# Attention weights of the output stage placed in PSUM instead of SBUF

## The diff under test

The weights of an image are no longer a tensor in SBUF but 112 columns of a PSUM tensor, cpre, whose first 384 columns hold constants that are turned at the start of the phase. ScalarE writes them there, and both VectorE multiplications read them there; their other operands and results stay in SBUF.

```diff
@@ -975,12 +975,12 @@
         pool_t = sb("pool_t", [C, 2, H])
         pooled = sb("pooled", [C, A])
         att = [sb(f"att{i}", [RED, A]) for i in range(2)]
-        weigh = sb("weigh", [C, A])
         outb = [sb(f"outb{i}", [C, HB * W]) for i in range(OUTS)]
         tp = [ctx.enter_context(nc.psum_tensor(f"tp{b}", [128, 1024], F32)) for b in range(2)]
         cp = [ctx.enter_context(nc.psum_tensor(f"cp{b}", [128, 512], F32)) for b in range(2)]
         ap = ctx.enter_context(nc.psum_tensor("ap", [128, 512], F32))
         cpre = ctx.enter_context(nc.psum_tensor("cpre", [128, 512], F32))
+        weigh = cpre[:, 384:384 + A]
```

## What the kernel has to compute

```python
x_h = x.mean(3) + x[..., :w // 2].mean(3) + x[..., :w // 4].mean(3)
x_w = x.mean(2) + x[:, :, :h // 2].mean(2) + x[:, :, :h // 4].mean(2)
y = jnp.concatenate([x_h, x_w], axis=2)
y = jnp.einsum('ncl,mc->nml', y, w1) + b1[None, :, None]
y = _h_swish(_bn1d(y, g1, be1, m1, v1))
xh, xw = (y[:, :, :h], y[:, :, h:])
a_h = jax.nn.sigmoid(jnp.einsum('nml,cm->ncl', xh, wh) + bh[None, :, None])[:, :, :, None]
a_w = jax.nn.sigmoid(jnp.einsum('nml,cm->ncl', xw, ww) + bw[None, :, None])[:, :, None, :]
out = x * a_w * a_h                      # x is 32 images of 128 channels, 56 x 56
out = lax.conv_general_dilated(out, wc, window_strides=(1, 1), padding=[(1, 1), (1, 1)], ...)
...
return out * jax.nn.sigmoid(out)
```

## Where the time went without the edit

| | |
|---|---|
| median of 3 runs | 6246.16 us |
| time of the profiled execution | 6245.02 us |
| its span in the profile | 6243.3 us |
| busy over the span: PE, POOL, DVE, ACT | 4951.5, 3685.7, 2408.8, 1506.8 us |
| chain that ended last, largest line | POOL y_ring L1077, 28% of the span |
| the chain from 5000 us to the end, by line | POOL y_ring L1077 72.2%, issue 19.2%, PE cp L1110 5.6% |
| busy in the stretch 5200 to 5500 us: PE, POOL, DVE, ACT | 244.31, 238.34, 164.89, 37.06 us |

### Its profile

One profiled execution on the slowest core, in us unless ns is written; L12 is line 12 of the kernel. 1 busy time (PEld: TensorE's weight loads), 2 busy tenths in 40 slices (PEclk: granted clock), 3 DMA queues, 4 the chain that ended last, 5 costly groups with the idle time before them and its releaser, 6 DMA issues. The chain is left out here.

```text
span 6243.3 us, 66489 instructions
## 1 busy us (share of the span) xinstructions
PE 4951.5 (79%) x20662; PEld 2758.2 (44%) x20662; DVE 2408.8 (39%) x4673; ACT 1506.8 (24%) x3672; POOL 3685.7 (59%) x3630
## 2 busy tenths in 40 slices
PE   8999999111898797898779878378878788888788
PEld 3566559110454444454444444134444444444444
DVE  0012227993222222222222222455555555555553
ACT  2233337330332232333223323011111111111111
POOL 0000000005787787788778775777777777777773
PEclk9999999555999898999889989689989899999889
DMA  8877769842333333332323322333333222222210
GB/s 169 185 184 195 194 168 284 277 159 79 101 110 103 101 107 94 90 92 87 87 82 95 89 83 59 118 94 99 103 113 93 83 79 81 81 81 85 95 49 32
DMA packets 840400, 711.27 MB, mean 114 GB/s; under 512 B 596073, under 2 KB 681711, under 8 KB 836091
## 3 DMA queue, kind: packets, MB, share of 16 engines
q1 hardware_dynamic: 666362, 466.30, 27.4%
q0 software_dynamic: 109312, 139.69, 8.1%
q10 hardware_dynamic: 64512, 102.79, 4.9%
HBM read 440.11 MB, written 385.75 MB: 132 GB/s over the span
## 5 line engine op out<-in xcount | busy, mean ns | idle before, releaser
L1077 POOL DMA_INDIRECT y_ring<-ye,index_o x1568 | 1733.2, 1105 | 462.3 <-issue 460.4
L754 POOL DMA_INDIRECT xe<-chunk,index x1568 | 1539.6, 982 | 477.3 <-issue 477.3
L1110 PE MATMUL cp<-padded,taps_o 128*128 128x448 f32 x4032 | 1663.6, 571 | 63.7 <-DVE padded L1298 63.7
L1110 PEld LDWEIGHTS cp<-padded,taps_o 128*128 128x128 f32 x4032 | 801.1, 203 | 832.3 <-issue 797.7
L882 ACT ACTIVATE hid<-hid_ps,b_cols 128x448 f32<-128x448 f32 x1120 | 709.3, 633 | 1632.8 <-PE hid_ps L836 1534.6
L844 PE MATMUL y_ps<-hid,w_sb 128*128 128x448 f32 x2240 | 956.5, 573 | 0.4 <-DVE yt L907 0.4
L836 PE MATMUL hid_ps<-xt,w_sb 128*128 128x448 f32 x2240 | 891.5, 541 | 1.5 <-DVE xt L901 1.5
L474 POOL MEMSET zeros<- 98x512 f32 x1 | 0.5, 525 | 1109.2 <-POOLq L105 1109.2
L1253 DVE SCALAR_TENSOR_TENSOR z<-y_ring,gates,z 128x128 f32<-128x128 f32 x1568 | 434.5, 346 | 555.5 <-DMA y_ring<-ye,index_o 538.9
L1176 ACT ACTIVATE outb<-cp,shift,s 128x448 f32<-128x448 f32 x224 | 162.1, 724 | 1912.2 <-PE cp L1110 1912.2
L901 DVE COPY xt<-xt_ps 128x448 f32<-128x448 f32 x280 | 174.9, 625 | 1148.5 <-PE xt_ps L827 1145.9
(11 more groups left out here) (192 smaller groups left out, 3736.7 us busy)
## 6 DMA issues: line engine op xcount, KB each, us to landing
xe<-zeros SPq DMA_DIRECT2D x16, 3920.0 KB
rows_in<-xe SPq DMA_DIRECT2D x280, 224.0 KB, 2.6
ye<-rows_out SPq DMA_DIRECT2D x280, 224.0 KB, 2.3
xin<-in_x_dram SPq DMA_DIRECT2D x256, 196.0 KB
conv<-rows ACTq DMA_DIRECT2D x256, 196.0 KB
pix<-conv SPq DMA_DIRECT2D x224, 224.0 KB, 5.0
xn<-hat SPq DMA_DIRECT2D x112, 448.0 KB, 4.3
chunk<-xn POOLq DMA_DIRECT2D x112, 448.0 KB, 3.8
```

The costliest lines, as they stand in the source:

```text
L754: pool.indirect_dma_start(out=xe[:, :], out_offset=bass.IndirectOffsetOnAxis(ap=index[ch][:, c, j:j + 1], axis=0), in_=chunk[ch][:, j * C: ...
L1077: pool.indirect_dma_start(out=y[ch][c][:, j * C:(j + 1) * C], out_offset=None, in_=ye[:, :], in_offset=bass.IndirectOffsetOnAxis(ap=index[ ...
L1110: last = pe.matmul(cp[i % 2][:, 0:HB * W], taps[:, t, :], padded[b][:, img, hb * HB + kh:hb * HB + kh + HB, kw:kw + W], start=(t == 0), st ...
```

## On the chip

The kernel now needs 2.3% less time.

With the weights in PSUM the kernel takes 6100.97 us (median of 4 runs, 6098.36 to 6106.69) beside 6245.02 us before (median of 4, 6243.33 to 6246.7): a ratio of 0.9771, with a 95% interval from 0.9754 to 0.9788. That is 144 us less. The profiled execution was the longest of the four, 6106.69 us with a span of 6104.9 us, so the two traces differ by 6243.3 - 6104.9 = 138.4 us.

The account below looks back on a forecast made before the run. GpSimd's gathers were taken to bound the output phase, with TensorE behind. Of 159 us of stretching under VectorE's multiplications about 155 us would go, so 6246 less 155 gives 6091 us, between 6078 and 6125.

Parts of the forecast that it names:

- The cause: Output phase: GpSimd seems shut out while VectorE's weight multiplications read two SBUF operands, stretching gathers to 4.15 and 3.16 us.
- What bounds the kernel: Output phase: GpSimd's gathers set the pace, 1733.2 us busy; TensorE is behind them, busy 244 of 300 us.
- The sum: Gathers: 1733.2 us less 1568 times 1.004 us leaves 159 us; about 155 us go, 6246 to 6091 us.
- the stretching that goes: Gathers under the two weight multiplications: about 155 of 159 us, about 5.2 us for each of 31 images.
- a few us that stay: Gathers: a few us of the 159 us are small delays elsewhere, not under the multiplications.
- The tail: End of output phase, after the last gather: stays as it was.
- The other side: Multiplications: operation shuts GpSimd out and PSUM slows them to 6.4 us; 6 us more per image, about 6430 us; slower 0.04.

## Looking back

### Why the prediction held

**The cause is shown.** VectorE's two multiplications per image, 3.43 us each, read both operands from SBUF, and while one ran GpSimd could not issue its gathers, which set the pace of the phase. With the weights in PSUM the multiplications are no faster (3.42 us), but the gathers run through: their busy time fell from 1733.2 to 1596.3 us, and the time from 6245 to 6101 us. With the weights of the first multiplication alone in PSUM, and all SBUF addresses kept, the kernel took 6187.1 us, and only the second multiplication still held GpSimd up. With both multiplications written as another operation but with SBUF operands it took 6248.0 us, as before: the operands decide, not the operation. Nor is it the length of a VectorE instruction, or PSUM as such: the two reductions of an image before the change (L1274 and L1276, up to 5.96 us) read a single tensor from SBUF and nothing from PSUM, and the 242 gathers beside them that no multiplication or sum touched took 1.02 us at most, for example:

```profile
5268.14 5.96 DVE L1276 TENSOR_REDUCE quarter<-summed 128x224 f32<-128x3136 f32 x1
...
5269.15 1.00 POOL L1077 DMA_INDIRECT y_ring<-ye,index_o  x1 [0.30 <-issue]
5270.45 1.00 POOL L1077 DMA_INDIRECT y_ring<-ye,index_o  x1 [0.30 <-issue]
```

**What bounds the kernel.** The prediction named the gathers, with TensorE behind them. That held, by less than it sounds: in the stretch from 5200 to 5500 us TensorE is busy 261 of 300 us after the change (244 before), and one more multiplication of 3.4 us per image, from PSUM, cost 8 us by the medians instead of the 3.4 us of the last image: with it the chain that ended last left the gathers 155 us before the end, where it had left them 89 us before, and ran along TensorE from there.

**The sum.** The prediction took 155 of 159 us of stretching as gone (159 us over 31 images are 5.1 us for each, not 5.2) and forecast 6091 us; measured are 6101 us, a gain of 144 us, or 138.4 us between the two profiled executions, in which the gathers' busy time fell by 136.9 us. The term that was mis-sized, by 18 us, is the stretching that goes: nearly all of the excess over 1.004 us per gather was put down to the multiplications, and the rest was taken as a few us that stay. Summed over the trace, the 84 gathers that touched a multiplication were 146 us over their plain 1.004 us before, and those that touch one after are 1 us over; all others were 13 us over before and 21 us after. The clear ones among these others lie under the sums of L1253, short SBUF-to-SBUF operations in runs of seven, for example, after the change:

```profile
5983.72 3.87 DVE L1253 SCALAR_TENSOR_TENSOR z<-y_ring,gates,z 128x128 f32<-128x128 f32 x14
5984.12 2.39 POOL L1077 DMA_INDIRECT y_ring<-ye,index_o  x1 [0.30 <-issue]
```

The gather ends at 5986.51 us, some 0.9 us after the first seven of the 14 sums are through (their run takes 1.94 us where the chain shows it alone), as the long ones did after a multiplication. There were 12 such gathers over 1.2 us after and 4 before, 8.0 and 3.5 us over in all. Of the rest of the 21 us some 5 us are the plain gather itself, whose median is 1.007 us after the change; the remainder is spread a few ns to a few tenths of a us at a time. How many gathers a run of sums holds differs from kernel to kernel: with the first weights alone in PSUM the others were 15 us over, and with the multiplications in pieces 24 us. So this part is not a fixed size, and no run took it by itself.

**The tail.** What follows the start of the last gather was taken as unchanged; it became 3.0 us shorter, 2.9 us of it in one stretch of TensorE work: TensorE was busy ahead of the last chunk (7.79 of 9 us, before 0.59 of 8), and its granted clock stood at 1.00 there instead of 0.84. No run varied this alone.

**The other side** of the prediction, which came to about 6430 us, supposed that the shutting out belongs to the operation and that a PSUM operand slows it to 6.4 us. Neither was so: the multiplications took 3.42 us, and no long gather lay under one.

The Trainium skill, "SBUF — State Buffer", section "SBUF: two separate sides", states the rule behind this: VectorE and GpSimd share a pair of SBUF ports, and a VectorE instruction with two SBUF inputs holds the pair for its whole length against a GpSimd operation that reads SBUF. The traces agree: gathers, which take their rows' indices (index_o) from SBUF, of 4.15 and 3.16 us beside two SBUF inputs, 1.00 to 1.02 us beside one. The same section of the Trainium skill says that whichever of the two starts first blocks the other fully; here that shows one way only. Before the change, in 31 of 32 images a gather that began earlier goes on for 0.84 us into the second multiplication, and the multiplication still takes 3.43 us.

### What to carry to other kernels

Where GpSimd's issue sets the pace, look in the timeline for gathers that end at a fixed distance after a VectorE instruction, here 0.87 to 0.88 us for all 62 long ones before the change: they are not slow, they are shut out, and the price is about what is left of that instruction when the gather meets it (here 2.4 us on average of 3.43), whatever the instruction's own place in the chain. Putting one of its two operands in PSUM takes the wait away (here 144 us of 6245); cutting it into short pieces takes away a part (here 89 us), and needs no PSUM. Before counting the gain, see which engine comes next: here TensorE, 87% busy after the change, has little room left.

### What the runs showed that was not expected

- GpSimd's own small vector work is shut out in the same way as the gathers: with the weights of the second multiplication alone in SBUF the index addition of 0.22 us took up to 3.49 us, 8 of the 113 were held in this way, and all together took 47.0 us in place of 25.4.
- A run of short VectorE instructions can act as one long one. With seven pieces of 0.62 us, all gathers but one got in between and were stretched by 0.44 us at most; that one took 3.97 us and ended 0.88 us after the last piece. The seven take 3.84 us together, less than 7 x 0.62 = 4.3 us, so they overlap by some 0.08 us at each of their six joins. What decides whether GpSimd gets in was not settled.
